# An eight-core transformer block: projection weights loaded in quarters by GpSimd, and the order of work computed anew

## The diff under test

Each half of Wk, Wq and Wv (1,024 KB) is now loaded as two quarters of 512 rows, each with its own semaphore. GpSimd issues quarters 0 and 1 at the start; it issues quarter i after quarter i-2 has landed, as one job per quarter in its queue, so that at most two are outstanding. The mask table follows quarter 4. TensorE waits for both quarters ahead of the first unit that uses a half. The job durations, the lags between engines and the scheduler's own constants are replaced, so all engines' orders come out anew. The core of the diff, with the other durations, waits and renamed keys left out:

```diff
-        return (0.43 if kind == "pv" and key[1] == 2 else 0.22) * step_us(s)
+        return (0.431 if kind == "pv" and key[1] == 2 else 0.2155) * step_us(s)
     if kind == "exp":
-        return 0.22 + 0.855 * step_us(key)
+        return 0.16 + 0.854 * step_us(key)
...
-LAG = {"pe": 0.36, "dve": 0.18, "act": 0.14, "pool": 0.15, "sp": 0.2}
+LAG = {"pe": 0.37, "dve": 0.3, "act": 0.26, "pool": 0.17, "sp": 0.2}
...
-WEIGHTS = {"K": [22.0, 62.0], "Q": [38.0, 72.0], "V": [49.0, 82.0]}
+WEIGHTS = {("wk", 0, 0): 14.0, ("wk", 0, 1): 22.0, ("wq", 0, 0): 31.0, ("wq", 0, 1): 40.0,
+           ("wv", 0, 0): 45.0, ("wv", 0, 1): 50.0, ("wk", 1, 0): 57.0, ("wk", 1, 1): 64.0,
+           ("wq", 1, 0): 69.0, ("wq", 1, 1): 74.0, ("wv", 1, 0): 79.0, ("wv", 1, 1): 84.0}
+LOADS = list(WEIGHTS)
...
-                        after.append(("weight", ("V", v[3])))
+                        after.append(("weight", ("wv", v[3], 1)))
...
-    job("pool", "weights", 1, ("weight", ("K", 0)))
-    job("pool", "weights", 2, ("weight", ("Q", 0)))
+    for i in range(2, 12):
+        job("pool", "load", i, ("weight", LOADS[i - 2]), ("load", i - 1) if i > 2 else None)
...
-            job("pool", "mask", s, ("exp", s), ("weights", 2), ("mask", s - 1) if s and masked(s - 1) else None)
+            job("pool", "mask", s, ("exp", s), ("load", 5), ("mask", s - 1) if s and masked(s - 1) else None)
...
-PACE = [1.153, 1.022, 1.024, 0.993]
-IDLE = [-0.08, 0.01, 0.05, 0.14]
+URGENT = {"ycopy": 1.7, "evict": 3.1, "exp": -1.1, "mask": 7.4, "bound": 7.6, "cmax": 3.9, "croot": 11.9,
+          "negc": -6.5, "zrow": -0.3, "zinv": 1.3, "zout": 8.8, "zback": 4.7, "rstd": -1.7, "final": -5.1,
+          "fadd": -6.8, "store": -7.7, "zstat": -1.9, "x1": -6.0, "resid": 17.3, "stats": -1.1, "weights": 9.5,
+          "turn": -0.5, "x1root": -5.3, "ln3": -4.1, "finish": 3.6, "zroot": -6.7, "zadd": -0.7, "xstat": 8.7,
+          "ones": -7.6, "square": 0.0, "feature": 3.4, "fstat": 5.3, "apply": 1.9, "ynorm": -0.3,
+          "froot": -11.1, "norm": 1.0, "token": -2.7, "load": -1.2}
+PACE = [1.162, 1.073, 1.016, 0.992]
+IDLE = [-0.1, 0.01, 0.01, -0.0]
...
-        x = max([landed[a] - (jobs[a][2] if a[0] == k[0] != "unit" and a in jobs else 0.0) for a in after], default=0.0)
+        x = max([landed[a] - (jobs[a][2] if a[0] == k[0] and a[0] not in ("unit", "pv") and a in jobs else 0.2 if
+                              a in jobs and jobs[a][0] == engine == "dve" else 0.0) for a in after], default=0.0)
...
+            for r in range(2):
+                if u[0] in "KQ" and u[1] == 0 and u[2] % 4 == 0:
+                    PE.wait_ge(s_w["wk" if u[0] == "K" else "wq", u[2] // 4, r], 16)
+                if u[0] == "V" and u[1:3] == (0, 0):
+                    PE.wait_ge(s_w["wv", u[3], r], 16)
...
-        def load(name, dst, src, h):
-            G.dma_start(out=dst[:, :, 512 * h:512 * h + 512],
-                        in_=src[:, 512 * h:512 * h + 512].rearrange("(c p) f -> p c f", p=128)
-                        ).then_inc(s_w[name, h], 16)
+        def load(i):
+            name, h, r = LOADS[i]
+            dst, src = {"wk": (wkb, wk_d), "wq": (wqb, wq_d), "wv": (wvb, wv_d)}[name]
+            if i >= 2:
+                G.wait_ge(s_w[LOADS[i - 2]], 16)
+            G.dma_start(out=dst[:, 4 * r:4 * r + 4, 512 * h:512 * h + 512],
+                        in_=src[512 * r:512 * r + 512, 512 * h:512 * h + 512].rearrange("(c p) f -> p c f", p=128)
+                        ).then_inc(s_w[name, h, r], 16)
...
+            if s == 0:
+                G.wait_ge(s_mk, 16)
...
-            elif kind == "weights" and key == 0:
-                G.memset(half[:], -0.5).then_inc(s_half, 1)
-                load("wk", wkb, wk_d, 0)
-                load("wq", wqb, wq_d, 0)
-                G.dma_start(out=mk[:].rearrange("p j f -> p (j f)"), in_=mk_d).then_inc(s_mk, 16)
-            elif kind == "weights" and key == 1:
-                G.wait_ge(s_w["wk", 0], 16)
-                load("wv", wvb, wv_d, 0)
-                load("wk", wkb, wk_d, 1)
-                G.wait_ge(s_half, 1)
-            elif kind == "weights":
-                G.wait_ge(s_w["wq", 0], 16)
-                load("wq", wqb, wq_d, 1)
-                load("wv", wvb, wv_d, 1)
-                G.wait_ge(s_mk, 16)
+            elif kind == "load":
+                if key == 0:
+                    G.memset(half[:], -0.5).then_inc(s_half, 1)
+                    G.wait_ge(s_half, 1)
+                load(key)
+                if key == 4:
+                    G.dma_start(out=mk[:].rearrange("p j f -> p (j f)"), in_=mk_d).then_inc(s_mk, 16)
...
-                    S.wait_ge(s_w["wk", 0], 16)
+                    S.wait_ge(s_w["wk", 0, 1], 16)
...
-                    S.wait_ge(s_w["wv", 0], 16)
+                    S.wait_ge(s_w["wv", 0, 1], 16)
```

More of the change, by code:

```diff
@@ L189, in job_us @@
         s = key if kind == "qk" else key[0]
-        return (0.43 if kind == "pv" and key[1] == 2 else 0.22) * step_us(s)
+        return (0.431 if kind == "pv" and key[1] == 2 else 0.2155) * step_us(s)
     if kind == "exp":
-        return 0.22 + 0.855 * step_us(key)
+        return 0.16 + 0.854 * step_us(key)
     if kind == "mask":
-        return 0.55 * len(STEPS[key][1])
+        return 0.47 * len(STEPS[key][1])
     if kind == "evict":
-        return {"V": 0.7, "K": 0.6, "Q": 0.72}[key[0]]
+        return {"V": 0.61, "K": 0.5, "Q": 0.6}[key[0]]
@@ L197, in job_us @@
     if kind == "square":
-        return 0.97 if key[1] == "K" else 1.22
+        return 0.88 if key[1] == "K" else 1.13
     if kind == "norm":
[L200 to L205, removed]
+        return 0.48 if key[1] == "K" else 0.6
@@ new lines, in job_us @@
+    return {"turnin": 0.45, "stats": 1.51, "apply": 0.74, "rstd": 0.92 if kind == "rstd" and key >= 10 else 0.6,
+            "feature": 1.25 if kind == "feature" and key >= 10 else 0.93, "token": 0.4,
+            "bound": 0.8, "cmax": 0.16, "croot": 0.55, "negc": 0.2, "ycopy": 1.14, "zrow": 0.5, "zinv": 0.15,
+            "zout": 0.35, "zback": 0.5, "ynorm": 0.61, "zadd": 0.6, "zstat": 1.51, "zroot": 0.9, "x1": 1.27, "xstat": 1.51,
+            "x1root": 0.9, "ln3": 0.74, "turn": 1.25, "fadd": 0.6, "fstat": 1.51, "froot": 0.9, "final": 1.34,
+            "finish": 0.68, "store": 0.4, "resid": 0.4, "ones": 0.2, "load": 0.6}[kind]
@@ L234, in jobs_of @@
         if i >= 10:
-            job("sp", "token", i, ("apply", i - 3 if i >= 13 else i % 3), ("weight", ("V", 0)) if i == 10 else None)
+            job("sp", "token", i, ("apply", i - 3 if i >= 13 else i % 3), ("weight", ("wv", 0, 1)) if i == 10 else None)
         job("dve", "stats", i, ("token", i), ("apply", i - 2) if i >= 2 else None)
@@ L270, in jobs_of @@
                     if v[1] == 0 and v[2] % 4 == 0:
-                        after.append(("weight", ("K", v[2] // 4)))
+                        after.append(("weight", ("wk", v[2] // 4, 1)))
                 elif v[0] == "Q":
@@ L274, in jobs_of @@
                     if v[1] == 0 and v[2] % 4 == 0:
-                        after.append(("weight", ("Q", v[2] // 4)))
+                        after.append(("weight", ("wq", v[2] // 4, 1)))
                 elif v[0] == "V":
@@ L394, in lay_out @@
     landed = {("token", i): x for i, x in LOADED.items()}
-    landed.update({("weight", (n, h)): x for n, both in WEIGHTS.items() for h, x in enumerate(both)})
+    landed.update({("weight", w): x for w, x in WEIGHTS.items()})
     free = {e: 0.0 for e in ("pe", "dve", "act", "pool", "sp")}
@@ L445, in next_pe @@
         return (a, 0) if a <= f + IDLE[t] else (f, 1)
-    while total > len(landed) - len(LOADED) - 6:
+    while total > len(landed) - len(LOADED) - len(WEIGHTS):
         best = None
@@ L514, in make_order @@
         pool.append((row_at + 9.0 * i, "biasrow", i))
-    pool.append((-400.0, "weights", 0))
+    pool.append((-400.0, "load", 0))
+    pool.append((-399.0, "load", 1))
     pool.append((landed["made", ("Q", 3, 7)] + 0.5, "wp", 0))
@@ L692, in build_nc @@
     s_bv = sem("s_bv")
-    s_w = {(n, h): sem(f"s_{n}{h}") for n in ("wk", "wq", "wv", "wp") for h in range(2)}
+    s_w = {w: sem("s_%s%d%d" % w) for w in LOADS}
+    s_wp = [sem(f"s_wp{h}") for h in range(2)]
     s_mk = sem("s_mk")
@@ L868, in pair @@
                 if a == ("O", 0, 0) and j < 8 and c % 4 == 0:
-                    PE.wait_ge(s_w["wp", c // 4], 16)
+                    PE.wait_ge(s_wp[c // 4], 16)
                 if a == ("F", 0, 0) and j < 8:
@@ L1538, in mask, with load_rows @@
             op.then_inc(s_mask, 1)
[L1540 to L1543, removed]
+        def load_rows(h):
+            G.dma_start(out=wpb[:, 4 * h:4 * h + 4, :],
+                        in_=wp_d[512 * h:512 * h + 512, :].rearrange("(c p) f -> p c f", p=128)
+                        ).then_inc(s_wp[h], 16)
         def bias_row(i):
@@ L1607, in pool_engine @@
                 G.wait_ge(s_unit, UNIT_N["Q", 3, 7])
-                load_rows("wp", wpb, wp_d, 0)
```

(3 more changed lines are left out.)

## The program it belongs to

```python
x = x + layernorm(attention(layernorm(x)))            # 16 heads of 64, softmax(q k^T / 8) v
    # mask: causal, and every fourth key column is dropped (cols % 4 != 3)
    # q, k, v, y: products with Wq, Wk, Wv, Wp (1024 x 1024), each with a bias
x = x + layernorm(layernorm(x) @ W[idx] + b[idx])     # idx = argmax(log_softmax(logits) - log(-log(u)))
```

## Baseline

| | before |
|---|---|
| time, median of 3 runs | 782.27 us (781.1 to 785.45) |
| the profiled execution, slowest core's span | 780.96 us, 779.8 us (core 6) |
| spans of cores 0 to 7 | 777.3, 765.2, 769.5, 763.3, 777.7, 774.6, 779.8, 777.6 us |
| PE (matmul) busy, core 6 | 674.5 us, 86% |
| ACT, DVE, POOL busy, core 6 | 65%, 57%, 27% |

### Its profile

How to read it: one execution, slowest core, us unless ns; L and a number is a source line. 1 busy time by engine, 2 the same in 40 slices (tenths; PEclk the granted TensorE clock), 3 DMA queues, 4 the chain that set the end, 5 groups by cost and what they waited for, 6 DMA issues and landing times.

```text
span 779.8 us, 17454 instructions; the slowest of 8 cores (763.3 to 779.8 us)
## 1 busy us (share of the span) xinstructions
PE 674.5 (86%) x5691; PEld 354.0 (45%) x5691; DVE 443.3 (57%) x744; ACT 504.3 (65%) x568; POOL 211.9 (27%) x363
## 2 busy tenths in 40 slices
PE   1761699999989989999999989899999999879956
PEld 1420244445555445555555544444545545334422
DVE  5622428798777444434243323377677767567586
ACT  3430243423558777778888876798888888558236
POOL 0000303453535132102111142231333234661200
PEclk9995799999999999999999999999999999889979
DMA  9979508975653030020700034433222222212324
GB/s 204 183 106 162 112 14 170 209 191 149 151 113 108 16 96 16 29 56 16 123 16 16 16 59 78 164 43 82 68 84 83 83 71 81 83 57 66 107 71 135
DMA packets 81125, 71.88 MB, mean 92 GB/s; under 512 B 60432, under 2 KB 66832, under 8 KB 81040
## 3 DMA queue, kind: packets, MB, share of 16 engines
q1 hardware_dynamic: 71936, 59.36, 29.4%
q0 software_dynamic: 8736, 11.14, 9.5%
q10 hardware_dynamic: 368, 0.27, 0.1%
HBM read 60.66 MB, written 8.52 MB: 89 GB/s over the span
## 4 chain that ended last, share of the span: by engine, by line
PE 62%; issue 15%; DVE 7%; DMA 6%; POOL 4%; ACT 4%; SPq 1%; another core or an unknown queue 0%; DVEq 0%; POOLq 0%; ACTq 0%
PE pj L853 21%; PE yab L973 20%; PE sps L921 8%; PE pj L898 7%; ACT Pr L1404 3%; DMA zr<-yev 2%; POOL Pr L1536 2%; DMA xin<-xq 2%; PE sps L923 1%; DVE yev L1166 1%; DMA zb<-zscr 1%; SPq L1648 1%; PE sps L1023 1%; PE sps L985 1%; PE pj L1023 1%
## 5 line engine op out<-in xcount | busy, mean ns | idle before, releaser
L1404 ACT ACTIVATE Pr<-sps,negc 128x1024 bf16<-128x1024 f32 (+1 forms) x416 | 431.3, 1080 | 131.8 <-PE sps L923 112.7
L973 PE MATMUL yab<-Pr,Vsb 64*65 64x512 bf16 (+3 forms) x1900 | 279.9, 347 | 15.2 <-DVE yev L1166 5.8
L973 PEld LDWEIGHTS yab<-Pr,Vsb 64*65 64x65 bf16 x1900 | 118.6, 107 | 129.4 <-issue 91.0
L1536 POOL TENSOR_TENSOR Pr<-Pr,mk_sb 128x172 bf16<-128x172 bf16 x192 | 110.3, 592 | 225.3 <-ACT Pr L1404 224.5
L921 PE MATMUL sps<-QY,Ksb 64*128 64x512 bf16 (+2 forms) x480 | 154.4, 343 | 3.1 <-ACT QY L1386 0.9
L923 PE MATMUL sps<-QY,Ksb 64*128 64x512 bf16 (+2 forms) x480 | 154.9, 344 | 0.0
L1176 DVE TENSOR_TENSOR QY<-yev,zb 64x512 bf16<-64x512 f32 x64 | 47.3, 740 | 56.3 <-DMA zb<-zscr 55.3
L921 PEld LDWEIGHTS sps<-QY,Ksb 64*128 64x128 bf16 x480 | 44.6, 94 | 43.5 <-issue 18.4
L853 PE MATMUL pj<-wpb,QY 64*128 64x512 bf16 x384 | 57.6, 389 | 6.6 <-DVE ff L1231 5.6
L1166 DVE COPY yev<-yab 65x1024 f32<-65x1024 f32 x32 | 39.0, 1218 | 26.5 <-PE yab L973 26.2
L1078 DVE TENSOR_TENSOR Vsb<-pj,bvb 128x512 bf16<-128x512 f32 x48 | 31.7, 685 | 30.0 <-PE pj L853 25.1
(11 more groups left out here) (176 smaller groups left out, 844.2 us busy)
## 6 DMA issues: line engine op xcount, KB each, us to landing
xin<-xkv SPq DMA_DIRECT2D x21, 512.0 KB, 4.4
xr<-xq SPq DMA_DIRECT2D x16, 512.0 KB, 3.5
zb<-zscr SPq DMA_DIRECT2D x31, 256.0 KB
xin<-xq SPq DMA_DIRECT2D x12, 512.0 KB, 4.9
out<-xr SPq DMA_DIRECT2D x12, 512.0 KB, 2.7
wkb<-wk POOLq DMA_DIRECT2D x2, 1024.0 KB, 17.9
wqb<-wq POOLq DMA_DIRECT2D x2, 1024.0 KB, 14.7
wvb<-wv POOLq DMA_DIRECT2D x2, 1024.0 KB, 11.9
```

The lines of the kernel that those rows point to most:

```text
L973: mm = PE.matmul(yab[0:65, 512 * hd + n0:512 * hd + n0 + w], Vsb[64 * row:64 * row + 64, c, 65 * h:65 * h + 65], Pr[64 * row:64 * row + 64 ...
L1404: A.activation(out=Pr[:, s % 4, :, 0:wide], in_=sps[s % 2][:, :, 0:wide], func=AF.Exp, bias=negc[:, k:k + 1], scale=0.125).then_inc(s_exp, 1)
L1536: op = G.tensor_tensor(out=view, in0=view, in1=mk[:, j:j + 1, :].broadcast_to([128, 2, BAND]), op=ALU.mult)
```

## Forecast, written ahead of the run

TensorE was taken as full from 92 us, so earlier gains should mostly reach the end: 14.6 us less 4 is some 11 us out of 782, giving 771 us, range 760 to 781.

## Timing with the edit

Change in run time: -1.6%.

The changed kernel takes 771.07 us (769.03 to 774.14), against 783.86 us (781.1 to 787.93) before in the runs compared: ratio 0.984, 95% interval 0.9805 to 0.9875. It is faster by 1.6%, some 12.8 us. Ratios, here and in the experiments, leave out the runs in which one die was held at a lower clock (medians do not), and each is to the kernel before as it ran beside them (785.86 us beside the experiments).

The account below looks back on a forecast made before the run.

Parts of the forecast that it names:

- The path: Before 92 us, slowest core: TensorE's 14.6 us wait for `cc` comes from roots queued behind GpSimd's weight issues; most goes.
- The 7.5 us that were to stay: TensorE's 7.5 us wait for `prodm`, the forerunner of `cc`, comes from late tokens with DMA engines 0.98 busy; it stays.
- The 4 us given back: GpSimd now waits for landings; where those come later than the order supposes, roots and masks wait too, costing some 4 us.
- Transfers to the end near 90 us: The transfers of the last weights were still to end near 90 us, as the loads move no fewer bytes.
- The clock, left without a price: TensorE also falls to clock 0.50 during the early waits; the prediction named this but gave it no time.
- The orders after 110 us taken as nothing: The new orders after 110 us may move a few microseconds either way; they were counted as nothing.
- The sum: Whole kernel: 14.6 us removed less 4 us given back, some 11 us gained out of 782.
- What the quarters do: Weight loads in quarters, issued only once there is room, keep GpSimd from standing before a full queue; no byte is removed.

## Afterwards

### Why the prediction was right, and where its terms were not

The prediction was 771 us: of TensorE's 14.6 us wait for the softmax bound `cc`, a small VectorE step, most would go, and some 4 us would be given back. Measured were 771.07 us.

The main cause: GpSimd stood still in front of its own weight loads, and the small reciprocal roots of the token tiles waited behind it, then VectorE's normalisation, then the small steps and evictions behind that in VectorE's queue, then TensorE. Moving the roots and masks ahead of those loads, and nothing else, in the kernel before took it to 769.22 us, ratio 0.9811, against 0.984 for the whole change. The new orders with the old loads made no gain (788.5 us, ratio 1.0045), and the new loads, laid out with the old durations and constants, made all of it (773.28 us, 0.9845).

Point by point:

- **The path.** The prediction said that the 14.6 us wait of TensorE for `cc` was a wait for GpSimd, held in front of its loads. That held. All eight cores waited 11.5 to 14.6 us for `cc` before, and none does after. The last step of the first such root started between 72.1 and 81.1 us before, by core, and starts between 60.1 and 63.4 us after. With the loads put back ahead of the roots it is 68.2 to 72.4 us, and the time 778.69 us.
- **The 7.5 us that were to stay.** The prediction put TensorE's wait for `prodm`, the VectorE step ahead of `cc`, down to late tokens and full DMA engines. It went to nothing. `prodm` needs no token: in the old order of VectorE it stood behind the statistics of two tiles, and those waited 6.03 us for a token. So the tokens were late, but only VectorE's order made TensorE wait for them. The change removes this twice over: the new order puts `prodm` ahead of the statistics (57.86 us, the statistics at 58.00), and the tokens are asked for at 48.65 us and not at 54.59. Each is nearly enough: with the new orders and the old loads no core waits for `prodm`, and with the new loads and the old constants none waits over 2.5 us. The gain did not rest on it: with the roots moved alone, this wait was still 8.3 us on the slowest core, and the gain was as large.
- **The 4 us given back.** Something was given back, but not by the cause named: the prediction had roots and masks wait for late landings. On core 6 the first three roots follow their statistics within 0.4 us, and the only issue that waits for a landing after the first root is the last one (3.52 us, to 75.12), with the first four roots and masks done and the next mask waiting for ScalarE until 80.74. On the mean of the eight cores the waits for `cc` and `prodm` had been 13.3 and 4.5 us, and the cores' spans are 11.2 us shorter, so some 6.6 us went elsewhere. TensorE is less busy later: between 110 and 230 us 113.3 us on the mean of eight cores before, 107.0 after, and 108.5 with the new orders and the old loads; with the old orders and the roots moved it is 111.5. The new loads with the old constants, whose orders come out anew as well, have 108.4. One wait there, for VectorE's Q eviction, is 4.7 us on core 6, against 2.0 before. That the newly laid orders fill the stretch less well is what these sums suggest; it was not tried by itself.
- **Transfers to the end near 90 us.** Wrong. From 80 to 92 us the DMA engines of core 6 were 0.85 busy before and are 0.15 after; the last quarter, issued at 75.12 us, landed 8.4 us later, where the last half had landed at 92.3 us.
- **The clock, left without a price.** The prediction named TensorE's fall to clock 0.50 and put no time to it. Before, two groups of eight matmuls on core 6 took 3.57 us each at that level, after the two long waits; the same group takes 1.89 us at clock 1.00. That is 3.4 us which went with the waits.
- **The orders after 110 us taken as nothing.** By the busy sums above they cost some microseconds there.
- **The sum.** The sum of 11 us came out at 12.8. Its main term held. That the time came out so near is in part luck: the `prodm` wait that was to stay went as well, the clock came back, and more was given back than the 4 us, from another cause.
- **What the quarters do.** The prediction gave them no worth of their own, since no byte is taken away. With the loads ahead of the roots, and the new orders on the other engines, halves take 788.5 us and quarters 778.69: they land sooner, so GpSimd stands until 71.8 us and not until 79.7, by the roots of the slowest core of each. With the roots ahead of the loads that is worth nothing that the runs show: halves reach 769.22 us so, in the old orders. Halves with the roots first in the new orders were not run.
- **Not every core gained the same.** In the two profiled executions core 6 gained 17.6 us and core 3 gained 5.7 (763.3 to 757.6): core 3 had been held less, its TensorE being busy 26.2 us between 50 and 92 us before, against 16.3 on core 6; after, both are at 38 to 39. The time follows the slowest core, so the chip gained less than core 6.

### What to carry to other kernels

A queue that issues loads and also does small work that other engines wait for should have no issue that must wait ahead of that work: look for a tiny operation as the releaser of a long wait, and follow it back through each in-order queue to the first engine that stood. When a long wait is moved by a reordering, see whether it has only passed to the next instruction behind the same stand, as it passed here from `cc` to the V eviction. Here the plainest proof of a change that does several things was the kernel before with one queue turned round.

### What the runs showed of the hardware

In the kernel before, a GpSimd load of a half (1,024 KB) kept GpSimd itself waiting ahead of the next half while the first was under way: no semaphore is named for those waits ("issue" in the profile), and on all eight cores each ended within 0.4 us of the earlier half's landing (on core 6 the first half of Wv, issued at 43.22 us and 11.2 us on its way, then the next issue at 54.80). Two quarters (512 KB each) were taken one after another without a hold (1.79 us for both, at the start of the changed kernel); more than two at a time were not tried. The mask table (129 KB) was taken at once behind a half (23.29 us, the half at 22.31 for 0.99 us). The Trainium skill, "DMA: Bandwidth & Descriptors", section "SWDGE vs HWDGE vs iDMA", says that GpSimd's software computes the descriptors of its loads and appends them to rings, and that only one such queue is allocated. The trace agrees in so far as the weight loads of core 6 landed in the order of their issue, before and after.

Quarters, two outstanding, kept the DMA engines fuller than halves in the same orders: in the stretch of 50 to 60 us the share is 1.02 to 1.10 on the eight cores with quarters and the loads ahead of the roots, against 0.68 to 0.87 with halves (packets count where they start, so that a share can pass 1). With quarters so, the second half of Wq had landed when GpSimd issued the last quarter, at 71.03 us (core 3); with halves, the issue that waited for it came at 78.75 (core 0).
